# Two layers of attention and experts: the heads of a quad interleaved over partitions, and the maxima of the first attention shifted by one place

## The diff under test

In the first attention all maxima units move ahead by one place: unit 0 stands behind the values of key tile 0, then two units stand behind the scores and one behind the values of each of key tiles 1 to 5. The second query operand `q2` of the two heads becomes one tensor, so the row of maxima and the row of shifts are each moved by one transfer instead of two. In the second attention the columns of the head weights are permuted so that partition 4d + h holds row d of head h; the four transfers per operand and half become one of 256 KB. The planner's assumed delays for these loads go from 4.5 to 3.5 us and from 5.0 to 4.0 us, which can alter its order.

```diff
@@ the order of the first attention @@
 AFTER_SCORES = {
     0: [("q", 0), ("q", 1)],
-    1: [("s", 0), ("s", 1)], 2: [("s", 3), ("s", 4)], 3: [("s", 6), ("s", 7)], 4: [("s", 9), ("s", 10)],
-    5: [("s", 12), ("s", 13)], 6: [("s", 15)],
+    1: [("s", 1), ("s", 2)], 2: [("s", 4), ("s", 5)], 3: [("s", 7), ("s", 8)], 4: [("s", 10), ("s", 11)],
+    5: [("s", 13), ("s", 14)],
 }
 AFTER_VALUES = {
-    1: [("s", 2), ("l", 0)], 2: [("s", 5)], 3: [("s", 8), ("r", 0)], 4: [("s", 11), ("n", 0)], 5: [("s", 14), ("g", 0)],
-    6: [("m", 0)],
+    0: [("s", 0)], 1: [("s", 3), ("l", 0)], 2: [("s", 6)], 3: [("s", 9), ("r", 0)], 4: [("s", 12), ("n", 0)],
+    5: [("s", 15), ("g", 0)], 6: [("m", 0)],
 }
@@ the rows of the first attention's queries (waits on row_loaded go from 64 to 32 a step) @@
-        q2 = [[sb(f"q2_{a}{h}", [P, T], F32R) for h in R2] for a in R2]
+        q2 = [sb(f"q2_{a}", [P, 2, T], F32R) for a in R2]
...
-                for h in R2:
-                    sp.dma_start(q2[k % 2][h][0:1, :].bitcast(F32), mrow[TT * h:TT * (h + 1), :].bitcast(F32)
-                                 ).then_inc(row_loaded, 16)
+                sp.dma_start(q2[k % 2][0:1, :, :].bitcast(F32), mrow[:, :].bitcast(F32)).then_inc(row_loaded, 16)
@@ plan1 @@
-            done[("loaded", 4 * n + 2 * item[2] + (kind == "q"))] = made + 4.5
+            done[("loaded", 4 * n + 2 * item[2] + (kind == "q"))] = made + 3.5
...
-            done[("freed", n, item[2] // TPB)] = clock["PE"] + 5.0
+            done[("freed", n, item[2] // TPB)] = clock["PE"] + 4.0
@@ load_heads of the second attention (waits on heads_loaded go from 128 to 32 a step) @@
                 for dst, src in ((kk, head[0]), (qq, head[1])):
-                    for h in R4:
-                        sp.dma_start(dst[k % 2][HEAD:P, h, half].bitcast(F32),
-                                     src[32 * h:32 * (h + 1), half].bitcast(F32)).then_inc(heads_loaded[j], 16)
+                    sp.dma_start(dst[k % 2][HEAD:P, :, half].bitcast(F32), src[:, half].bitcast(F32)
+                                 ).then_inc(heads_loaded[j], 16)
@@ the host's layout of the head weights (the part columns follow: row % 32 becomes row // 4) @@
     def head_columns(w):
         w = w.reshape(128, 16, 8)
-        return _np.concatenate([w, w, w, _np.zeros_like(w)], axis=2).reshape(128, 4, 128)
+        rows = _np.concatenate([w, w, w, _np.zeros_like(w)], axis=2).reshape(128, 4, 4, 32)
+        return rows.transpose(0, 1, 3, 2).reshape(128, 4, 128)
```

More of the change, by code:

```diff
@@ L494, in shift_columns @@
                 if k:
-                    sp.wait_ge(row_loaded, 64 * k)
+                    sp.wait_ge(row_loaded, 32 * k)
                 sp.dma_start(tcol[:, :], d["shift"][k // PAIRS, 2 * (k % PAIRS):2 * (k % PAIRS) + 2, :]
@@ L500, in shift_rows @@
             def shift_rows(k):
-                for h in R2:
-                    head = 2 * (k % PAIRS) + h
-                    sp.dma_start(q2[k % 2][h][1:2, :].bitcast(F32), d["shift"][k // PAIRS, head:head + 1, :]
-                                 ).then_inc(row_loaded, 16)
+                head = 2 * (k % PAIRS)
+                sp.dma_start(q2[k % 2][1:2, :, :].bitcast(F32), d["shift"][k // PAIRS, head:head + 2, :].unsqueeze(0)
+                             ).then_inc(row_loaded, 16)
             def max_rows(k, u):
                 sp.wait_ge(read, u + 1)
-                for h in R2:
-                    sp.dma_start(q2[k % 2][h][0:1, :].bitcast(F32), mrow[TT * h:TT * (h + 1), :].bitcast(F32)
-                                 ).then_inc(row_loaded, 16)
+                sp.dma_start(q2[k % 2][0:1, :, :].bitcast(F32), mrow[:, :].bitcast(F32)).then_inc(row_loaded, 16)
             def sums(k, u):
@@ L545, in _ @@
             sp.wait_ge(sums_moved, 64 * (STEPS0 - 1))
-            sp.wait_ge(row_loaded, 64 * STEPS0)
+            sp.wait_ge(row_loaded, 32 * STEPS0)
             sp.wait_ge(cols_loaded, 16 * STEPS0)
@@ L552, in _ @@
             for a in R2:
-                for h in R2:
-                    ins = nc.gpsimd.memset(q2[a][h][0:D0, :].bitcast(F32), 0.0)
+                ins = nc.gpsimd.memset(q2[a][0:D0, :, :].bitcast(F32), 0.0)
             ins.then_inc(cleared, 1)
@@ L635, in unit @@
                         v.wait_ge(hi_done, 4 * k + 2 * x + h + 1)
-                        ins = nc.vector.scalar_tensor_tensor(q2[k % 2][h][D0:P, cols], buf[D0:P, h, :],
+                        ins = nc.vector.scalar_tensor_tensor(q2[k % 2][D0:P, h, cols], buf[D0:P, h, :],
                                                              m.q_bias[D0:P, head:head + 1],
@@ L776, in _ @@
                         if kt == 0 and j == 0:
-                            pe.wait_ge(row_loaded, 64 * (n + 1))
+                            pe.wait_ge(row_loaded, 32 * (n + 1))
                         keys = ds(batch(n) + P * kt, P)
@@ L784, in _ @@
                             nc.tensor.matmul(buf, m.ak[:, keys], qq[n % 2][h][:, ts(j, BLK)], start=True, stop=False)
-                            ins = nc.tensor.matmul(buf, m.kb[:, keys], q2[n % 2][h][:, ts(j, BLK)],
+                            ins = nc.tensor.matmul(buf, m.kb[:, keys], q2[n % 2][:, h, ts(j, BLK)],
                                                    start=False, stop=True)
@@ L1615, in load_heads @@
                 if k:
-                    sp.wait_ge(heads_loaded[j], 128 * k)
+                    sp.wait_ge(heads_loaded[j], 32 * k)
                 sp.wait_ge(headed, 4 * k + 2 * j + 2)
                 for dst, src in ((kk, head[0]), (qq, head[1])):
-                    for h in R4:
-                        sp.dma_start(dst[k % 2][HEAD:P, h, half].bitcast(F32),
-                                     src[32 * h:32 * (h + 1), half].bitcast(F32)).then_inc(heads_loaded[j], 16)
+                    sp.dma_start(dst[k % 2][HEAD:P, :, half].bitcast(F32), src[:, half].bitcast(F32)
+                                 ).then_inc(heads_loaded[j], 16)
             def max_rows(k, x):
@@ L1644, in _ @@
                 sp.wait_ge(rope_loaded[j], 16 * len(ROPE_DMAS))
-                sp.wait_ge(heads_loaded[j], 128 * STEPS1)
+                sp.wait_ge(heads_loaded[j], 32 * STEPS1)
             for x in R2:
@@ L1710, in put_head @@
                                         ALU.mult).then_inc(signed_done, 1)
-                pool.wait_ge(heads_loaded[j], 128 * k)
+                pool.wait_ge(heads_loaded[j], 32 * k)
                 pool.wait_ge(signed_done, at - 3)
@@ L1831, in unit @@
                         pe.wait_ge(rope_copied, 8 * rope_fills(k) - 4 + 4 * half)
-                        pe.wait_ge(heads_loaded[half], 128 * (k + 1))
+                        pe.wait_ge(heads_loaded[half], 32 * (k + 1))
                 if kind == "e":
@@ L2257, in part_columns @@
         for at, rest in ((2, row // 32 == 1), (4, row // 32 == 2),
-                         (6, row % 32 // 8 == 1), (8, row % 32 // 8 == 2)):
+                         (6, row // 4 // 8 == 1), (8, row // 4 // 8 == 2)):
             c[:, at] = rest
             c[:, at + 1] = _np.where(rest, -1.0, 1.0)
-        c[:, 10] = row % 32 == 24
+        c[:, 10] = row // 4 == 24
         return c
```

## What the kernel has to compute

```python
# first attention: 16 heads of 64, no mask
q = (z @ wq @ fcq_w + fcq_b).reshape(b, n, 16, 64)      # k and v alike
scores = einsum('bihd,bjhd->bhij', q, k) / 8
out = einsum('bhij,bjhd->bihd', softmax(scores), v).reshape(b, n, 1024) @ fco_w + fco_b
# second attention: 16 heads of 8, one rotary part of 32 shared by all heads, causal
scores = einsum('bqhd,bkhd->bhqk', q, k) + einsum('bqr,bkr->bqk', q_rope, k_rope)[:, None]
w = softmax(where(causal, -inf, scores / sqrt(40)))
attn = einsum('bhqk,bkhd->bqhd', w, v).reshape(2, 1024, 128) @ W_o
```

## The kernel as it stood

| | |
|---|---|
| Median of 3 runs | 1582.03 us (1573.64 to 1583.08) |
| Profiled execution | 1581.75 us, span 1580.0 us |
| TensorE (PE) busy | 1401.1 us, 89% |
| VectorE / ScalarE / GpSimd busy | 956.1 / 799.8 / 856.1 us |
| TensorE busy from 200 to 400 us (first attention) | 193.75 us, granted clock 1.00 |
| TensorE busy from 1080 to 1120 us (second attention) | 32.54 us, granted clock 0.90 |
| Transfers `l_kk<-l_head` and `l_qq<-l_head` | 64 each, 64 KB, 2.0 us from issue to landing |
| Rotary load `l_qq<-qr` on ScalarE's queue | 4, 768 KB, 7.0 us from issue to landing |

### Profiler output for the unedited kernel

One profiled execution on the slowest core, in us unless ns is written; L12 is line 12 of the kernel. 1 busy time (PEld: TensorE's weight loads), 2 busy tenths in 40 slices (PEclk: granted clock), 3 DMA queues, 4 the chain that ended last, 5 costly groups with the idle time before them and its releaser, 6 DMA issues. The chain is left out here.

```text
span 1580.0 us, 18468 instructions
## 1 busy us (share of the span) xinstructions
PE 1401.1 (89%) x6286; PEld 802.1 (51%) x6286; DVE 956.1 (61%) x1656; ACT 799.8 (51%) x1183; POOL 856.1 (54%) x685
## 2 busy tenths in 40 slices
PE   7698999999999999999569876998888896699998
PEld 5344444444444444444258634444444444478776
DVE  4755666555666666564666577665546624656665
ACT  4243444444444344444244452655555574788886
POOL 0277777777778777777225414455554231244443
PEclk9699999999999999999769987999989997899999
DMA  3000000000000000000030003101211103000000
GB/s 103 2 1 15 14 15 15 15 2 15 15 15 15 15 14 15 15 7 23 0 106 1 1 4 91 28 23 40 60 41 28 28 1 125 1 1 7 8 7 7
DMA packets 25589, 37.09 MB, mean 23 GB/s; under 512 B 9751, under 2 KB 15288, under 8 KB 24984
## 3 DMA queue, kind: packets, MB, share of 16 engines
q1 hardware_dynamic: 23896, 32.78, 7.2%
q10 hardware_dynamic: 1600, 3.15, 0.7%
HBM read 21.11 MB, written 1.30 MB: 14 GB/s over the span
## 5 line engine op out<-in xcount | busy, mean ns | idle before, releaser
L578 POOL TENSOR_TENSOR psum_k<-psum_k,prob 128x1024 f32<-128x1024 f32 x186 | 454.6, 2465 | 88.1 <-ACT prob L621 88.1
L621 ACT ACTIVATE prob<-pair 128x1024 f32<-128x1024 f32 x256 | 251.0, 1027 | 417.4 <-PE pair L785 417.4
L642 DVE TENSOR_REDUCE mx<-pair 128x2 f32<-128x1024 f32 x256 | 303.9, 1221 | 112.5 <-PE pair L726 112.4
L1759 DVE CUSTOM_DVE_ANT_0 l_banks<-l_banks,causal 128x128 f32<-128x128 f32 (+7 forms) x256 | 189.5, 782 | 102.4 <-PE l_banks L1797 102.1
L757 PE MATMUL pv<-prob,c_all 128*64 128x512 f32 x1024 | 247.7, 605 | 0.0
L784 PE MATMUL pair<-qq,ak 128*128 128x512 f32 x512 | 221.3, 432 | 3.8 <-issue 3.1
L1669 ACT ACTIVATE l_prob<-l_banks 128x1024 f32<-128x1024 f32 (+7 forms) x256 | 156.5, 653 | 133.7 <-PE l_banks L1816 133.2
L785 PE MATMUL pair<-q,kb 128*128 128x512 f32 x512 | 203.4, 397 | 0.0
L1985 POOL TENSOR_TENSOR silu_rest<-silu,silu_lead 128x512 fp32r<-128x512 f32 x72 | 93.5, 1298 | 143.5 <-ACT silu_lead L2044 143.5
L1721 POOL TENSOR_SCALAR_AFFINE_SELECT l_prob<-l_prob 128x128 f32<-128x128 f32 x256 | 72.3, 294 | 177.0 <-ACT l_prob L1669 175.2
L1797 PE MATMUL l_banks<-l_kk,l_qq 128*128 128x512 f32 (+3 forms) x384 | 122.1, 411 | 37.1 <-DMA l_qq<-l_head 20.4
(11 more groups left out here) (235 smaller groups left out, 2230.5 us busy)
## 6 DMA issues: line engine op xcount, KB each, us to landing
rb<-scratch_sums SPq DMA_DIRECT2D x30, 256.0 KB
whole_r<-in_w SPq DMA_DIRECT2D x2, 2304.0 KB, 11.5
l_kk<-l_head SPq DMA_DIRECT2D x64, 64.0 KB, 2.0
l_qq<-l_head SPq DMA_DIRECT2D x64, 64.0 KB, 2.0
l_qq<-qr ACTq DMA_DIRECT2D x4, 768.0 KB, 7.0
l_qq<-qr SPq DMA_DIRECT2D x2, 768.0 KB, 5.8
x<-in_x SPq DMA_DIRECT2D x4, 256.0 KB, 4.9
whole_r<-in_up SPq DMA_DIRECT2D x1, 1024.0 KB, 5.2
```

What stands on the lines that cost most here:

```text
L578: nc.gpsimd.tensor_tensor(total[:, h, :], total[:, h, :], prob[kt % 4][:, h, :], ALU.add).then_inc(summed, 1)
L621: nc.scalar.activation(prob[kt % 4][:, :, ts(j, BLK)], buffer("ST", at)[:, :, :], ACT.Exp, scale=D0 ** -0.5).then_inc(exp_done, 1)
L642: nc.vector.reduce_max(mx[:, x % 2, :, x // 2], buf[:, :, :], AX.X).then_inc(read, 1)
L1759: ins = nc.vector.tensor_tensor_reduce(scores[:, 0:s_width(t)], scores[:, 0:s_width(t)], hidden, 1.0, -3e38, ALU.add, ALU.max, mx[:, g, t: ...
```

## A guess before measuring

TensorE was taken to set the first attention's pace, busy 193.75 of 200 us. From 1582 us, 18 (first attention) and 9 (second) were subtracted: 1555 us, 8 times in 10 between 1540 and 1571.

## Measured

Change in run time: -1.7%.

The changed kernel took 1553.95 us (median of 4 runs, 1552.27 to 1557.49) against 1580.18 us before (median of 4, measured along with it); the ratio is 0.9833 with a 95% interval of 0.981 to 0.9855, some 26 us. The profiled execution took 1553.95 us, span 1552.2 us.

A forecast was written before the change was run, and what follows sets the result against it.

The forecast's parts named there:

- No new wait of note: First attention: same buffer ring pattern one key tile earlier; bias rows, now one transfer, had stalled TensorE only 0.3 us.
- About 18 us from the first attention: First attention: nearly all 15 TensorE waits for the merged maxima, 20.5 us, go, giving about 18 us.
- Two transfers land some 5 us after the start: Second attention, quad's head loads: two transfers issued in about 1.5 us, landing some 5 us after the start.
- three waits of about 2.5 us go: Second attention: three of TensorE's 7 waits for the quad's heads (19.3 us in all) vanish, about 2.5 us each.
- Four waits beside the rotary load shrink by 1 us each: Second attention, beside the 768 KB rotary load: same bytes, rotary load about 7 us, so only 1 us less each.
- the 9 us of the second attention: Second attention: about 11 us from shorter head waits, 9 counted since other engines' turns close part of the gap.
- Nothing counted for slow products: Shorter gaps may spare slow matmuls like those at 1120 us; nothing counted for them.
- The feared reordering by the planner: Second attention: scores before 8 us loads, 36 us lost against 18 gained, 1600 us; slower by over 1%: 0.04.

## Afterwards

### Why the time was right, and where its two halves were off

The change put the first attention's last maxima unit one key tile earlier, and merged the transfers of the second attention. It was forecast at 1555 us, 18 us from the first and 9 us from the second. It took 1553.95 us, about 26 us less than before, but nearly all of that comes from the first attention. The first part was right in its mechanism and a little too small, the second wrong in size and partly in sign. That the sum came out within a few microseconds is luck: the two errors offset each other.

**The main cause.** In the first attention TensorE is the engine that sets the pace, and once in each of 15 steps it stood idle for about 1.37 us, because the transpose of the maxima came so shortly behind the last unit that VectorE had to reduce and merge. That is 20.5 us. With the unit one key tile earlier the wait is gone from the trace, and the step went from 43.9 to 42.5 us. With the order alone put back, all else as changed, the wait was 20.5 us again and the kernel took 1576.12 us, 0.9982 (0.9959 to 1.0005) of the time before. With the second attention alone put back, it took 1556.38 us, 0.9837 (0.979 to 0.9885), against 0.9833 for the whole change.

**No new wait of note: right.** What is left between the second and the last of the transposes is 1.8 us in 7 pieces. No wait for the rows that now come by one transfer is among them; with the second attention put back it was 0.2 us, where it was 0.3 us before.

**About 18 us from the first attention: too cautious.** The prediction took some 2.5 us off the 20.5 us. Nearly the whole wait came back as time: from the first to the last transpose the kernel took 655.8 us with the old order and the rest changed, and 636.4 us after the whole change, 19.4 us less. The measured times of the two, 0.9982 and 0.9833 of the time before, put the order at some 23 us, each good to about 4 us. In the profiles of before and after the first attention seems to give even 27.7 us, but about 4 us of that is one slow step in the profiled execution of before, in which a VectorE instruction took 3.08 us in place of 1.23 us and TensorE waited 2.79 us, followed by 9 us at a mean granted clock of 0.81; between the same transposes the kernel before took 662.6 us, and the one with the old order 655.8 us.

**Two transfers land some 5 us after the start, and three waits of about 2.5 us go: mis-sized.** The three waits without a rotary load beside them were 1.86, 1.12 and 2.18 us before, 5.2 us together and not 7.5. The issue was counted about right (1.2 us in place of 5 to 7 us), the landing was not. A transfer of 256 KB landed 4.2 us after its issue in the median for the keys and 5.4 us for the queries, where one of 64 KB took 2.0 us; the load alone took 6.1 us where it had taken 7.2 us. Before, the slow issue cost little: while SyncE issued the next transfer, the engines moved the last. The Trainium skill's page "DMA: Bandwidth & Descriptors", section "Anatomy of one DMA — SWDGE (gpsimd) path", gives a fixed 2.0 us and bytes over 436 GB/s for transfers that GpSimd issues; an estimate by it is 2.6 us for 256 KB. These were issued by SyncE and move within the chip's SBUF to 32 partitions, and the measured 4.2 and 5.4 us decide.

**Four waits beside the rotary load shrink by 1 us each: wrong in sign.** They went from 14.1 us in all (3.13, 3.74, 3.21, 4.05) to 17.0 us (4.01, 4.42, 4.04, 4.52), and one such load from 8.5 to 9.4 us. Without the rotary loads the four waits shrank to one of 0.73 us, the second attention from 360.5 to 340.5 us, and the kernel to 0.973 of the time before. So the rotary load is what makes these waits long, and fewer issues do not help against it. That the DMA engines are the limit there is argued: in that load (1058.9 to 1068.4 us of the changed kernel, 40 equal slices, tenths of the 16 engines' busy share) they were 90% busy or more in nearly every slice from 1060.3 to 1066 us; TensorE went on at 1068.33.

```profile
DMA  0000069999999879999999999999999630000000
```

The Trainium skill's page "DMA: Bandwidth & Descriptors", section "Queues, rings and completion order", says that each DMA engine takes packets in turn from the queues it has work for. The trace agrees so far as both loads, on two queues, end late: the heads after 9.4 in place of 6.1 us, the rotary part after 7.8 us where it took 7.0 us beside eight small transfers. The turns themselves no run here shows.

**So the 9 us of the second attention were some 1 to 3 us.** The stage took 362.3 us before, 363.3 us with its own part of the change put back, 360.5 us after, and 361.8 us in two other runs with the two transfers. The waits without a rotary load did shrink, from 1.86, 1.12 and 2.18 us to 0.70, none and 0.79 us, about the three times 1 us that a load became shorter, not the three whole waits that were counted. That is 3.7 us less, and the four others grew by 2.9 us. TensorE's idle time in the stage stayed as it was, 51.2 us before and 51.9 us after.

**Nothing counted for slow products: right here, since the gaps stayed.** TensorE was busy 311.1 us in the stage before and 308.6 us after. Where the gaps did shrink, without the rotary loads, the busy time fell by 9.1 us, to 299.5 us at a mean granted clock of 0.96 in place of 0.93, nearly as much as the idle time did (10.9 us).

**The feared reordering by the planner did not happen.** With the old delays and the new transfers the stage took 361.8 us and the kernel 0.9859 (0.9819 to 0.9899) of the time before. The shorter delays move 6 of 600 items.

**What stays open.** Why packets of one large transfer take longer than those of four small ones: with the same interleaved heads and eight transfers the engines' busy time per load fell from 3.3 to 1.6 us, so it is the merging, but whether the four packets in a row to one partition or the number of packets in flight is at fault was not tried. How much of the four long waits is the sharing of the DMA engines and how much TensorE's own wait for the rotary load was not parted. Of the 26 us, 19.4 to 23 us are the order; the difference of 2.8 us between the kernel before and the one with the old order alone is not clear of zero.

### What to carry to other kernels

On the engine that sets the pace, a short wait that returned every step was worth nearly its full sum here, since independent work of that engine could be put in its place: read the wait's releaser, and move the releaser's work one slot earlier. Before merging small transfers, look whether the engines that move the bytes are idle between them; what is saved in issue can be given back in landing, as it was here beside another large transfer (9.4 us in place of 8.5 us). When two profiles are compared, compare step by step: one slow step in one execution looked here like 4 us of gain.

### What the runs showed of the hardware that was not expected

- Two transfers of 256 KB into 32 partitions kept the DMA engines 80% busy or more for most of the load while the rate fell from 400 GB/s to mostly 50 to 190 GB/s; eight of 64 KB with the same bytes kept them at a mean share of 0.21 (0.54 with two) and needed 7.4 us in place of 6.1 us.
- Four transfers that SyncE issues as ScalarE issues a rotary load took 4.2 us to issue, and 2.4 to 3.0 us for the same operand with no rotary load beside them; the next four, with the rotary load still under way, took 2.5 to 3.0 us. The rotary load on ScalarE's queue landed in 7.0 us (median) before, 7.8 us beside the two large transfers, and 5.9 us beside eight interleaved ones.
